# Step sizes spread over the partitions two groups at a time, from a DRAM copy that is written by four transfers, in an audio tower kernel

## The chip, the cores and the metric

The kernel runs on one core of a Trainium2 chip. The metric is the device time of one execution in microseconds, as the median of several runs.

## What is computed

```python
def reference(x, ...):
    h = tok(x, W, pos_embed)              # patches of 64 samples, stride 32: 249 tokens of 128 channels, 16 sequences
    h = h + attn(layernorm(h), ...)
    h = h + ffn(layernorm(h), ...)        # 8 experts, the best 2 for each token
    return h

def attn(x, A, D_skip, WB, bB, WC, bC, Wdt, bdt, Wlin, blin, Wdec, bdec):
    y = x
    for i in range(2):
        dt = softplus(y @ Wdt[i] + bdt[i])                       # step sizes, 128 channels
        Bm, Cm = y @ WB[i] + bB[i], y @ WC[i] + bC[i]            # 16 states
        a = exp(dt[..., None] * A[i])                            # decay, 128 channels x 16 states
        b = (dt * y)[..., None] * Bm[:, :, None, :]
        h = linear_scan(a, b)                                    # h[t] = a[t] * h[t-1] + b[t]
        out = einsum('bldn,bln->bld', h, Cm) + D_skip[i] * y
        y = relu(out) @ Wlin[i] + blin[i]
    return y @ Wdec + bdec
```

## The kernel before

The 16 sequences make 8 tiles of 2 sequences, 498 tokens each, with the channels on the partitions. With 2 layers that is 16 slots, one after the other. The order in which tiles and layers take the slots is written out in `run_slots` (lines 221 to 240): two tiles alternate, so that one slot's scans run while the next slot's inputs are prepared. Slots 5 to 12 or so come from a hardware loop, the others are written out.

**A slot.** 128 channels x 16 states are 2048 rows of a scan, 16 groups of 128 partitions. A group holds 8 channels, each repeated for 16 states. `group(i)` (line 246) is (i mod 4) * 4 + i // 4: one group from each quarter of the channels in turn. For each group i:

- SyncE (SP) has the step sizes dt of the 8 channels copied to 128 partitions, `spread_steps`, lines 332 to 339. They are read from DRAM as a broadcast, into buffer `spreadt[i % 8]` (AHEAD = 8), and raise the semaphore `steps_in[i % 8]`. Before that SP waits until the exponential of group i - 8 is done (`exp_done`), which frees the buffer.
- ScalarE (ACT) waits for that semaphore and makes the decay, exp(A * dt), line 673 in a buffer of 4. It may be up to four groups ahead of the scan.
- TensorE (PE) spreads dx = dt * y over 128 partitions by a matmul from `S_dx` into PSUM, line 1339.
- VectorE (DVE) multiplies this by B (the drive, line 958) and scans (line 979).
- GpSimd (POOL) multiplies two groups' states by C (line 459), and PE sums over the states (line 1238).

**The next slot's inputs.** ACT makes softplus in four steps; DVE makes dt (`step`, line 846) behind scan 4. SP writes dt to the DRAM tensor `steps` at i == 12 (`keep_steps`, lines 326 to 330), behind the issue of spread 12, and issues spreads 13 to 15 behind it. POOL makes dx and its low part, ACT its high part. After the slot's last spread SP copies these into `S_dx` by four transfers (`place_dx`, lines 341 to 351); the last of them waits for `steps_kept`, and only then comes the next slot's first spread. SP works strictly in order. At the start of the program `keep_steps(0, 0)` runs before the slots, and SP waits for `steps_kept` before the first spread (lines 353 to 356).

```python
            def keep_steps(x, par):
                ready = fixed(x + 1)
                sp.wait_ge(dt_done, ready)
                sp.dma_start(steps[par], dt[:].rearrange("p (b t) -> p b t", b=PER_TILE)).then_inc(steps_kept, 16)
```

When the scans are over, 70 blocks of 128 routed tokens go through the experts (PE lines 1401 to 1461), and the results are summed.

Of the kernel before, what the change touches and what calls it, by code (L numbers as in the profile page):

```python
# [16 lines left out]
AHEAD = 8  # L17
# [18 lines left out]
def audio_tower(nc, x_rows, w_tok, pos, a_cols, w_dt, w_b, w_c, w_lin, w_dec, vecs, w_r, b_r, w_up, w_down,  # L36
                spread, gather, eye, before, small, places, out):
    f32, f32r, bf16, i32 = mybir.dt.float32, mybir.dt.float32r, mybir.dt.bfloat16, mybir.dt.int32
    queue = nc.dram_tensor("queue", (QUEUE_ROWS, ROW), f32, kind="Internal").ap()
    steps = nc.dram_tensor("steps", (2, CHANNELS, PER_TILE, LENGTH), f32, kind="Internal").ap()  # L40
    results = nc.dram_tensor("results", (TOP * RESULT, CHANNELS), f32, kind="Internal").ap()
    ALU, ACT, AX = mybir.AluOpType, mybir.ActivationFunctionType, mybir.AxisListType

    with ExitStack() as ctx:
# [49 lines left out]
        S_dx = [sb(f"S_dx{p}", [128, 2, TOK], f32r) for p in range(2)]  # L94
        spreadt = [sb(f"spreadt{k}", [128, PER_TILE, LENGTH]) for k in range(AHEAD)]
        decay = [sb(f"decay{k}", [128, PER_TILE, LENGTH]) for k in range(4)]
# [84 lines left out]
        steps_kept, rep_dx = sem("steps_kept"), sem("rep_dx")  # L181
        steps_in = [sem(f"steps_in{k}") for k in range(AHEAD)]
        exp_done, b_done, scan_done = sem("exp_done"), sem("b_done"), sem("scan_done")
# [62 lines left out]
        def group(i):  # L246
            return (i % 4) * 4 + i // 4
# [57 lines left out]
        def _(sp):  # L305
# [20 lines left out]
            def keep_steps(x, par):  # L326

                ready = fixed(x + 1)
                sp.wait_ge(dt_done, ready)
                sp.dma_start(steps[par], dt[:].rearrange("p (b t) -> p b t", b=PER_TILE)).then_inc(steps_kept, 16)  # L330

            def spread_steps(h, par, i):

                freed = fixed(16 * h + i - (AHEAD - 1))
                if not (early(h, 1) and i < AHEAD):
                    sp.wait_ge(exp_done, freed)
                of = steps[par][GCH * group(i):GCH * group(i) + GCH, :, :].rearrange("j b t -> j (b t)")
                sp.dma_start(spreadt[i % AHEAD][:].rearrange("p b t -> p (b t)"),
                             of.unsqueeze(0).to_broadcast([STATES, GCH, TOK])).then_inc(steps_in[i % AHEAD], 16)

            def place_dx(x, par):
# [6 lines left out]
                sp.dma_start(S_dx[par][64:128, 0, :].bitcast(f32), dx_lo[0:64, :].bitcast(f32)).then_inc(s_in[0], 16)  # L348
                kept = fixed(16 * (x + 1))
                sp.wait_ge(steps_kept, kept)  # L350
# [4 lines left out]
            sp.dma_start(S_dx[0][64:128, 0, :].bitcast(f32), dx_lo[0:64, :].bitcast(f32)).then_inc(s_in[0], 16)  # L355
            sp.wait_ge(steps_kept, 16)

            def slot(h, layer, after, project, embed, route=(None,) * 4):
                par = parity_of(h, layer)
                for i in range(GROUPS):  # L360
                    spread_steps(h, par, i)
                    if early(h, 1) and i == 1:
                        sp.dma_start(S_dx[0][0:64, 1, :].bitcast(f32), dx_lo[64:128, :].bitcast(f32)).then_inc(s_in[1], 16)
                    if project and i == 12:
                        keep_steps(project[0], 1 - par)
                if project:
                    place_dx(project[0], 1 - par)
# [148 lines left out]
        def _(act):  # L516
# [149 lines left out]
            def slot(h, layer, after, project, embed, route=(None,) * 4):  # L666
                at = place(h, layer)
                par = parity_of(h, layer)
                for i in range(GROUPS):
                    act.wait_ge(steps_in[i % AHEAD], 16 * (2 * h + i // AHEAD + 1))  # L670
                    if not (early(h, 1) and i < 4):
# [134 lines left out]
        def _(dve):  # L806
# [34 lines left out]
            def step(x):  # L841

                dve.wait_ge(zlog_done, x + 1)
                if not early(x, 1):
                    dve.wait_ge(steps_kept, 16 * x)
                nc.vector.scalar_tensor_tensor(out=dt[:], in0=zpre[:], scalar=0.0, in1=zexp[:], op0=ALU.max,
# [669 lines left out]
```

## Time and profile before

| | |
|---|---|
| median of 3 runs | 742.68 us |
| lowest, highest | 739.88, 743.37 us |
| the profiled execution | 742.0 us |
| its span in the trace | 740.2 us |
| granted TensorE clock, mean share of full speed | 0.824 |
| DMA packets | 70608, 105.25 MB |

The trace's times count from the start of the span. In the rows, "idle before <-releaser" is the time that the engine stood still ahead of an instruction and what ended it. A transfer's row on SP's queue (SPq) is the time that SP needed to issue it, not the transfer itself.

### The profile page before, as it was taken

To read this page: it belongs to the slowest core of one execution; us is meant where nothing else is said; L and a number is where in the kernel's file an instruction comes from. 1 tells how busy PE (TensorE), PEld (TensorE's weight loads), DVE (VectorE), ACT (ScalarE), POOL (GpSimd) and SP (SyncE) were. 2 spreads that over 40 slices of the span, in tenths; PEclk is the share of its full clock that TensorE was granted. 3 is DMA by queue.
4 is the path that set the end of the run, shared out by engine and by line. 5 is a ranking of instruction groups with operands and counts; after the bars stand their busy time and mean duration, and the time that the engine had idled before them with its cause. 6 is when DMAs were issued, how large, how long until landed. Compare 5 with 4: busy or idle time off the path is not lost. (4 is left out here: it accounts for less than half of the span.)

```text
span 740.2 us, 12608 instructions
## 1 busy us (share of the span) xinstructions
PE 536.9 (73%) x2610; PEld 287.6 (39%) x2611; DVE 577.4 (78%) x1148; ACT 404.0 (55%) x816; POOL 493.7 (67%) x424
## 2 busy tenths in 40 slices
PE   5466854987888678687687777658569977999920
PEld 3121221323233223223222322212249966999910
DVE  3188999899999999999999999598835433444438
ACT  3163754766566666576476554545346644666600
POOL 0037667566598789879869958586855566667653
PEclk8575986898877898797799767868779999999975
DMA  8876674865866748568486485448022222222245
GB/s 235 212 192 147 166 180 113 233 155 125 205 148 180 182 119 234 130 169 207 110 218 170 134 213 153 110 109 207 19 47 60 68 70 70 67 63 58 63 147 198
DMA packets 70608, 105.25 MB, mean 142 GB/s; under 512 B 13865, under 2 KB 64910, under 8 KB 70320
## 3 DMA queue, kind: packets, MB, share of 16 engines
q1 hardware_dynamic: 60368, 91.15, 49.1%
q0 software_dynamic: 7584, 9.18, 4.3%
q10 hardware_dynamic: 2624, 4.58, 1.8%
q8 instruction: 10, 0.16, 0.1%
q14 instruction: 22, 0.18, 0.1%
HBM read 81.15 MB, written 15.98 MB: 131 GB/s over the span
## 5 line engine op out<-in xcount | busy, mean ns | idle before, releaser
L459 POOL TENSOR_TENSOR hc_all<-state_all,C 128x996 f32<-128x996 f32 x128 | 272.1, 2127 | 147.1 <-DVE state_all L979 107.0
L979 DVE TENSOR_TENSOR_SCAN state_all<-decay,psum 128x498 f32<-128x498 f32 x256 | 300.6, 1177 | 2.3 <-ACT decay L673 1.9
L673 ACT ACTIVATE decay<-spreadt,acol 128x496 f32<-128x496 f32 x256 | 178.9, 705 | 126.5 <-DMA spreadt<-steps 81.2
L1339 PE MATMUL psum<-S_dx,spreadr 128*128 128x498 f32 x256 | 164.2, 656 | 94.1 <-DVE state_all L979 47.5
L958 DVE TENSOR_TENSOR psum<-psum,B 128x498 f32<-128x498 f32 x256 | 168.6, 663 | 23.9 <-PE psum L1339 23.1
L1339 PEld LDWEIGHTS psum<-S_dx,spreadr 128*128 128x128 f32 x256 | 56.3, 224 | 237.6 <-DVE state_all L979 138.9
L486 POOL DMA_INDIRECT results<-hT,goes_now x70 | 69.4, 992 | 47.1 <-issue 25.8
L1238 PE MATMUL psum<-hc_all,gath 128*32 128x498 f32 x512 | 89.3, 781 | 14.1 <-POOL hc_all L459 13.9
L438 POOL DMA_INDIRECT queue<-staged,seats x64 | 83.1, 1299 | 24.4 <-issue 12.8
L1419 PE MATMUL psum<-moe_all,hc_all 128*128 x560 | 77.9, 283 | 10.2 <-DVE hc_all L1084 9.9
L1093 DVE TENSOR_TENSOR hT<-psum,moe_all 128x128 f32<-128x128 f32 x70 | 20.4, 292 | 79.2 <-DMA results<-hT,goes_now 74.5
L1409 PE MATMUL psum<-hT,hc_all 128*128 128x128 f32 x560 | 76.3, 280 | 0.7 <-ACT hT L741 0.7
L1419 PEld LDWEIGHTS psum<-moe_all,hc_all 128*128 128x128 f32 x560 | 68.8, 194 | 15.4 <-issue 14.5
L1409 PEld LDWEIGHTS psum<-hT,hc_all 128*128 128x128 f32 x560 | 70.1, 196 | 2.0 <-issue 1.0
L756 ACT COPY hc_all<-moe_all 128x516 f32 x70 | 43.5, 622 | 49.3 <-DVE hc_all L1084 46.2
L1084 DVE TENSOR_SCALAR hc_all<-psum,hc_all 128x128 f32<-128x128 f32 x140 | 42.3, 343 | 6.5 <-PE psum L1409 3.6
L746 ACT ACTIVATE hc_all<-psum,hc_all 128x128 f32<-128x128 f32 x140 | 44.1, 370 | 0.9 <-PE psum L1409 0.9
L1197 PE MATMUL psum<-Y,wdt 128*128 128x498 f32 x32 | 28.4, 986 | 7.5 <-DVE Y L839 6.4
L1238 PEld LDWEIGHTS psum<-hc_all,gath 128*32 128x32 f32 x512 | 11.6, 124 | 51.6 <-POOL hc_all L459 31.5
L1255 PE MATMUL psum<-wr,xn 128*128 128x8 f32 x64 | 16.0, 378 | 12.6 <-DVE xn L870 12.6
L741 ACT COPY hT<-psum 128x128 f32<-128x128 f32 x70 | 18.3, 262 | 10.1 <-PE psum L1403 9.5
L1229 PE MATMUL psum<-Y,dskip 128*32 128x498 f32 x128 | 22.9, 797 | 0.4 <-ACT act_y L584 0.4
(177 smaller groups left out, 615.7 us busy)
## 6 DMA issues: line engine op xcount, KB each, us to landing
spreadt<-steps SPq DMA_DIRECT2D x256, 249.0 KB, 5.3
xg<-queue SPq DMA_DIRECT2D x70, 64.5 KB, 1.9
steps<-dt SPq DMA_DIRECT2D x16, 249.0 KB, 2.6
S_dx<-dx_lo SPq DMA_DIRECT2D x32, 124.5 KB, 2.3
S_dx<-dx_hi SPq DMA_DIRECT2D x30, 124.5 KB, 2.3
moe_all<-w_down SPq DMA_DIRECT2D x1, 2560.0 KB, 22.2
moe_all<-w_up SPq DMA_DIRECT2D x1, 2064.0 KB, 12.5
moe_all<-results SPq DMA_DIRECT2D x8, 256.0 KB, 6.5
```

The lines of the kernel that those rows point to most:

```text
L438: nc.gpsimd.indirect_dma_start(out=queue, out_offset=bass.IndirectOffsetOnAxis(ap=seats[0:n, j, k:k + 1], axis=0), in_=staged[0:n, j, k, : ...
L459: nc.gpsimd.tensor_tensor(hc_all[:, (i % 8) * TOK:(i % 8 + 2) * TOK].rearrange("p (g n) -> p g n", g=2), state_all[:, i % 4:i % 4 + 2, :], ...
L486: nc.gpsimd.indirect_dma_start(out=results, out_offset=bass.IndirectOffsetOnAxis(ap=goes_now[b][:], axis=0), in_=ysb[b][:], in_offset=None ...
L673: nc.scalar.activation(decay[i % 4][:, :, 1:LENGTH], spreadt[i % AHEAD][:, :, 1:LENGTH], ACT.Exp, scale=acol[:, layer, group(i):group(i) + ...
L746: ins = nc.scalar.activation(hid[b][:, f, :], up_out(b, f), ACT.Relu, bias=up_w[b][:, HIDDEN + f:HIDDEN + f + 1])
L756: nc.scalar.copy(up_w[b][:], up_all[:, bass.ds(e, 1), :].rearrange("p e n -> p (e n)")).then_inc(up_copied, 1)
L958: nc.vector.tensor_tensor(bank(DX + i % 4), bank(DX + i % 4), B[par][:], ALU.mult).then_inc(b_done, 1)
L979: nc.vector.tensor_tensor_scan(state[i % 4], decay[i % 4][:].rearrange("p b t -> p (b t)"), bank(DX + i % 4), 0.0, ALU.mult, ALU.add).then ...
L1238: ins = nc.tensor.matmul(psum[32 * quad:32 * quad + 32, NSUM * BANK:NSUM * BANK + TOK], gath[:, group(i) % 4, :], hc[i % 8][:], start=Fals ...
L1339: nc.tensor.matmul(bank(DX + i % 4), spreadr[:, g % 8, :], S_dx[par][:, g // 8, :], start=True, stop=True).then_inc(rep_dx, 1)
L1409: ins = nc.tensor.matmul(up_out(b, f), up_w[b][:, 128 * f:128 * (f + 1)], xT[b][:], start=True, stop=True)
L1419: ins = nc.tensor.matmul(bank(4 + b, 128), hid[b][:, f, :], down_all[:, bass.ds(e, 1), 128 * f:128 * (f + 1)].rearrange("p e n -> p (e n)" ...
```

## The change

The DRAM tensor `steps` gets another layout: for each of 8 pairs of groups, 8 channels, 2 groups, 498 tokens. The two groups of a pair (i and i + 1, i even) lie one behind the other for each channel, so that each partition's piece of the spread is 3984 bytes long, where it was 1992. dt is written into this layout by four transfers, one for each quarter of the channels (32 partitions). Each has 4 blocks of 8 rows on the DRAM side. One spread is issued for two groups, at even i, into two adjacent buffers; it waits for the exponential of group i - 7, and there are four semaphores `steps_in` where there were eight. The size of the buffers is the same. Waits on `steps_kept` count 64 for each dt where they counted 16.

```diff
@@ -37,7 +37,7 @@
-    steps = nc.dram_tensor("steps", (2, CHANNELS, PER_TILE, LENGTH), f32, kind="Internal").ap()
+    steps = nc.dram_tensor("steps", (2, GROUPS // 2, GCH, 2, TOK), f32, kind="Internal").ap()
@@ -92,7 +92,8 @@
-        spreadt = [sb(f"spreadt{k}", [128, PER_TILE, LENGTH]) for k in range(AHEAD)]
+        spread_all = sb("spread_all", [128, AHEAD, PER_TILE, LENGTH])
+        spreadt = [spread_all[:, k, :, :] for k in range(AHEAD)]
@@ -179,7 +180,7 @@
-        steps_in = [sem(f"steps_in{k}") for k in range(AHEAD)]
+        steps_in = [sem(f"steps_in{k}") for k in range(AHEAD // 2)]
@@ -327,16 +328,18 @@
                 sp.wait_ge(dt_done, ready)
-                sp.dma_start(steps[par], dt[:].rearrange("p (b t) -> p b t", b=PER_TILE)).then_inc(steps_kept, 16)
+                quarters = steps[par].rearrange("(b u) j v n -> u v b j n", u=2)
+                for a in range(4):
+                    sp.dma_start(quarters[a // 2, a % 2, :, :, :], dt[32 * a:32 * a + 32, :]).then_inc(steps_kept, 16)
 
             def spread_steps(h, par, i):
 
-                freed = fixed(16 * h + i - (AHEAD - 1))
+                freed = fixed(16 * h + i - (AHEAD - 2))
                 if not (early(h, 1) and i < AHEAD):
                     sp.wait_ge(exp_done, freed)
-                of = steps[par][GCH * group(i):GCH * group(i) + GCH, :, :].rearrange("j b t -> j (b t)")
-                sp.dma_start(spreadt[i % AHEAD][:].rearrange("p b t -> p (b t)"),
-                             of.unsqueeze(0).to_broadcast([STATES, GCH, TOK])).then_inc(steps_in[i % AHEAD], 16)
+                of = steps[par][i // 2, :, :, :].rearrange("j v n -> j (v n)")
+                for_two = spread_all[:, i % AHEAD:i % AHEAD + 2, :, :].rearrange("p g b t -> p (g b t)")
+                sp.dma_start(for_two, of.unsqueeze(0).to_broadcast([STATES, GCH, 2 * TOK])).then_inc(steps_in[i % AHEAD // 2], 16)
@@ -346,19 +349,20 @@
-                kept = fixed(16 * (x + 1))
+                kept = fixed(64 * (x + 1))
                 sp.wait_ge(steps_kept, kept)
...
-            sp.wait_ge(steps_kept, 16)
+            sp.wait_ge(steps_kept, 64)
...
                 for i in range(GROUPS):
-                    spread_steps(h, par, i)
+                    if i % 2 == 0:
+                        spread_steps(h, par, i)
@@ -667,7 +671,7 @@
-                    act.wait_ge(steps_in[i % AHEAD], 16 * (2 * h + i // AHEAD + 1))
+                    act.wait_ge(steps_in[i % AHEAD // 2], 16 * (2 * h + i // AHEAD + 1))
@@ -842,7 +846,7 @@
-                    dve.wait_ge(steps_kept, 16 * x)
+                    dve.wait_ge(steps_kept, 64 * x)
```

SP's own order shows where the transfers stand. Before, from the first write of dt (line 330) over slot 0 to the S_dx transfers at its end:

```order
L330 DMA steps<-dt 128x498
L355 DMA S_dx<-dx_lo 64x498
L338 DMA spreadt<-steps 128x1x498 x2
L363 DMA S_dx<-dx_lo 64x498
L338 DMA spreadt<-steps 128x1x498 x11
L330 DMA steps<-dt 128x498
L338 DMA spreadt<-steps 128x1x498 x3
L345 DMA S_dx<-dx_hi 64x498
```

The same piece of SP's order now (dt's write is line 333, the spread line 342):

```order
L333 DMA steps<-dt 4x8x498 x4
L358 DMA S_dx<-dx_lo 64x498
L342 DMA spread_all<-steps 128x1x996
L367 DMA S_dx<-dx_lo 64x498
L342 DMA spread_all<-steps 128x1x996 x6
L333 DMA steps<-dt 4x8x498 x4
L342 DMA spread_all<-steps 128x1x996
L348 DMA S_dx<-dx_hi 64x498
```

The write of dt is four issues where it was one, and the spreads are half as many, each twice as long. The spread of group 13 has moved from behind the slot's write of dt to ahead of it, since it goes with that of group 12. The other engines' instructions stay in their places.

## Rows read from the trace of the kernel before

**Rows 1.** The page: busy time of engines, and the span in 40 slices.

```profile
PE 536.9 (73%) x2610; PEld 287.6 (39%) x2611; DVE 577.4 (78%) x1148; ACT 404.0 (55%) x816; POOL 493.7 (67%) x424
...
DVE  3188999899999999999999999598835433444438
```

**Rows 2.** The page, costliest groups: busy, mean ns | idle before, releaser.

```profile
L979 DVE TENSOR_TENSOR_SCAN state_all<-decay,psum 128x498 f32<-128x498 f32 x256 | 300.6, 1177 | 2.3 <-ACT decay L673 1.9
...
L958 DVE TENSOR_TENSOR psum<-psum,B 128x498 f32<-128x498 f32 x256 | 168.6, 663 | 23.9 <-PE psum L1339 23.1
```

**Rows 3.** Waits of the whole span: us in total, times, longest.

```profile
ACT decay L673 <- DMA spreadt<-steps: 81.2, 43, 7.5
...
PE psum L1339 <- DMA S_dx<-dx_lo: 46.3, 17, 5.2
...
DVE psum L958 <- PE psum L1339: 23.1, 15, 6.3
```

**Rows 4.** Timeline of SP, 300 to 312 us: start, us, engine, line.

```profile
305.61 0.46 SPq L348 DMA_DIRECT2D S_dx<-dx_lo  x1
...
307.24 5.07 SPq L338 DMA_DIRECT2D spreadt<-steps  x8
```

**Rows 5.** Timeline of all engines, slot 9's first groups.

```profile
310.86 0.71 ACT L673 ACTIVATE decay<-spreadt,acol 128x496 f32<-128x496 f32 x1 [4.03 <-DMA spreadt<-steps]
...
311.88 0.71 ACT L673 ACTIVATE decay<-spreadt,acol 128x496 f32<-128x496 f32 x1 [0.31 <-DMA spreadt<-steps]
...
312.62 1.18 DVE L979 TENSOR_TENSOR_SCAN state_all<-decay,psum 128x498 f32<-128x498 f32 x1
```

**Rows 6.** The same, slot 2.

```profile
101.89 0.71 ACT L673 ACTIVATE decay<-spreadt,acol 128x496 f32<-128x496 f32 x1 [7.11 <-DMA spreadt<-steps]
...
102.63 1.19 DVE L979 TENSOR_TENSOR_SCAN state_all<-decay,psum 128x498 f32<-128x498 f32 x1 [1.20 <-ACT decay L673]
```

**Rows 7.** The same, slot 15.

```profile
500.42 0.71 ACT L673 ACTIVATE decay<-spreadt,acol 128x496 f32<-128x496 f32 x1 [6.21 <-DMA spreadt<-steps]
...
501.16 1.19 DVE L979 TENSOR_TENSOR_SCAN state_all<-decay,psum 128x498 f32<-128x498 f32 x1 [0.67 <-ACT decay L673]
```

**Rows 8.** The same, slot 1.

```profile
70.94 0.71 ACT L673 ACTIVATE decay<-spreadt,acol 128x496 f32<-128x496 f32 x1 [7.46 <-DMA spreadt<-steps]
...
72.32 1.18 DVE L979 TENSOR_TENSOR_SCAN state_all<-decay,psum 128x498 f32<-128x498 f32 x1
```

**Rows 9.** Busy time by stretch: PE, PEld, DVE, ACT, POOL, PEclk, DMA share, GB/s.

```profile
307.00:321.00 14.00, 11.64 (x54) 4.05 (x54) 13.97 (x24) 8.25 (x14) 9.09 (x5) 0.81 0.97 244
```

**Rows 10.** Timeline of all engines, from dt's first write to the first scan.

```profile
30.10 0.34 SPq L330 DMA_DIRECT2D steps<-dt  x1
...
34.80 1.56 SPq L338 DMA_DIRECT2D spreadt<-steps  x2
...
38.98 0.71 ACT L673 ACTIVATE decay<-spreadt,acol 128x496 f32<-128x496 f32 x1 [0.60 <-DMA spreadt<-steps]
...
40.65 1.18 DVE L979 TENSOR_TENSOR_SCAN state_all<-decay,psum 128x498 f32<-128x498 f32 x1
```

**Rows 11.** The page, DMA issues: KB each, median us from issue to landing.

```profile
spreadt<-steps SPq DMA_DIRECT2D x256, 249.0 KB, 5.3
...
steps<-dt SPq DMA_DIRECT2D x16, 249.0 KB, 2.6
S_dx<-dx_lo SPq DMA_DIRECT2D x32, 124.5 KB, 2.3
...
spread_in<-spread SPq DMA_DIRECT2D x1, 512.0 KB, 3.9
```

**Rows 12.** Timeline of SP, 316 to 331 us.

```profile
321.62 0.32 SPq L330 DMA_DIRECT2D steps<-dt  x1
322.05 2.06 SPq L338 DMA_DIRECT2D spreadt<-steps  x3
329.04 0.50 SPq L345 DMA_DIRECT2D S_dx<-dx_hi  x1
```

## The prediction, made before the changed kernel ran

> **What bounds the kernel now.** I began with the page's busy times and its 40 slices: VectorE is busy 577.4 us, the most of any engine, and at eight tenths or more from the third slice to the 29th but for one [rows 1]. That stretch is the scan stage, 16 slots of 16 groups. The costliest groups give one group's price: a scan of 1177 ns and a drive of 663 ns, so some 1.8 us a group and 28 to 31 us a slot [rows 2]. A change to transfers therefore moves the time only where VectorE would have to wait for it.
>
> The table of waits says how often that happens. ScalarE waits 81.2 us in 43 pieces for step sizes, so it looks like a large prize; but VectorE waits for ScalarE's exponentials only 1.9 us in 2 pieces. Its other wait, 23.1 us, is for TensorE, which in turn waits 46.3 us for the transfers of dx_lo [rows 3]. The reader should see that ScalarE absorbs the step sizes' lateness with its lead over the scan, and that only the two pieces reach the bound.
>
> Where does ScalarE wait? The boundary of two slots shows it. SP issues the first dx_lo piece at 305.61, the second behind it, and only then, at 307.24, the next slot's spreads [rows 4]. The first exponential starts at 310.86, after 4.03 us of waiting, the second at 311.88, and the scan that needs the first starts at 312.62 [rows 5]. The exponential was over at 310.86 + 0.71 = 311.57, so 1.05 us of slack is left. This slot stands for eleven: nine have 1.05 to 1.5 us, two have 2 us or more. Four more are shorter, and the start of the program is the last: slots 2 and 15 have none (101.89 + 0.71 = 102.60 against 102.63; 500.42 + 0.71 = 501.13 against 501.16), slot 1 has 0.67 (71.65 against 72.32), slot 3 in the same way 0.57, the start 0.96 (39.69 against 40.65) [rows 6 to 8, 10].
>
> **The spreads.** 256 transfers of 249 KB become 128 of 498 KB; SP's issue falls by 128 times about half a microsecond, but in the bursts SP isn't late, the engines are: from 307 to 321 us they are 0.97 busy and move 244 GB/s [rows 9]. So this saving is costed at nothing. What matters is the landing. Today the first group can go on when its own 249 KB are in. Afterwards it waits for its neighbour's too. Call the extra time e. The second single lands 1.02 us behind the first (311.88 against 310.86) [rows 5], and if bytes rule, e is that: 1.03 us. The least is the rate at which dt is written: 249 KB land after 2.6 us and 124.5 KB after 2.3, so 0.6 us is the part for 249 KB and 2.0 the fixed part; a pair would take 1.2 us where the single took 1.03, and e is 0.17. The nearest row by direction and length of run is the load of spread_in, DRAM to SBUF in 4096-byte runs: 512 KB in 3.9 us, less 2.0 fixed, is 1.9 us, or 1.85 for 498 KB, so e = 0.82 [rows 11]. I take that. The Trainium skill (DMA: Bandwidth & Descriptors, "Anatomy of one DMA") fits a transfer as about 2.0 us plus its bytes over 436 GB/s. By it a further 255,000 bytes are 0.58 us, an estimate, which would make the whole sum 2.5 us instead of the one below; the 1.02 us between two landings here speaks against it for this broadcast source.
>
> Where slack covers e it costs nothing, which is so in eleven slots. Slots 2 and 15 pay 0.82 - 0.03 = 0.79 each, slot 1 pays 0.15, slot 3 pays 0.25. Together 1.98 us. If the cover were gone in the eleven, each would pay what e exceeds its slack by (rival A).
>
> Within a slot, the second group of a pair is ready with the first, so the odd groups gain and the even ones are e late. A buffer pair is freed by the later of two exponentials, a lead of 7 groups instead of 8; at 1.8 us each it is 12 us against a latency of 5.3 [rows 2, 11]. Nothing.
>
> **dt's write.** One issue becomes four. In the steady slots: dt is issued at 321.62, the next spreads follow at 322.05, and what needs the written dt (the last dx_lo piece and the next slot's spreads) is issued after dx_hi, which goes at 329.04 [rows 12]. Three more issues of 0.32 us put the last pair back by 1 us; its exponentials are 7 groups of 1.8 us, some 12 us, off. Hidden. The VectorE step that overwrites dt waits for the write of one slot before, a whole slot away. Hidden.
>
> At the start there is no cover: dt is issued at 30.10, and the first spread goes only when it is in DRAM, at 34.80 [rows 10]. SP waits for the write in any case, and three more issues of 0.34 us lie beside that wait, so they cost nothing. The transfers themselves may. The trace before shows no transfer whose DRAM side starts with so few blocks. If each quarter is dealt over all engines, the delay is 0. If its outermost dimension of 4 decides, four of the sixteen engines carry all 249 KB, four times the 0.6 us derived above: +1.8 us. At the broadcast's rate it is four times 1.03, +3.1 us. I take 1.8, because each quarter starts with 4 blocks on the DRAM side, which is the one thing that changed in kind, and writing rows are the nearest. The Trainium skill (DMA: Bandwidth & Descriptors, "Why a DMA increments its semaphore by 16 and not by 1") states that the number of engines is the largest up to 16 that divides the slowest dimension of both sides. With 4 blocks against 32 partitions that is 4, the same 1.8 us.
>
> The start then pays 1.8 + 0.82 - 0.96 = 1.66 us, and nothing behind it runs on a clock of its own, so all of it is kept.
>
> **Sum.** 1.66 + 1.98 = 3.64 us on the profiled execution's 742.0 us (span 740.2 and 1.8 around it): **745.6 us**. That execution lies 0.7 below the median of the three runs, 742.68, so the forecast is 0.4% above the median. A measurement of this kernel can tell about 0.5% from no change (3.7 us); the forecast lies just inside. The mixture-of-experts stage after the scans keeps every instruction and isn't touched.
>
> **The rivals.**
> A, the pair outlasts the slack: slower. Point of decision: e above 1.05 us. If a 3984-byte piece read by 16 states at once is served worse per byte, or queues behind the dx_lo pieces, e might be 1.5. Then the start pays 2.3, slots 2 and 15 1.5 each, slots 1 and 3 0.8 and 0.9, and the nine about 0.3 each: 9.7 us, 751.7. For it: ScalarE already waits at every slot's start. Against it: no row has a broadcast costing more than 1.03 us for 249 KB.
> B, both costs at their upper rows (e = 1.03, dt +3.1): start 3.2, slots 2 and 15 1.0 each, slots 1 and 3 0.8 together: 6 us, 748.0. This also is the case in which the runs are cut in two again and the change doesn't do what it says. For it: the same source is read, in the same order of addresses.
> C, both at their lower rows (e = 0.17, dt +0): 0.3 us, 742.3, no change.
> D, faster. Half as many runs leave the engines free earlier, and the dx pieces land sooner. VectorE's 23.1 us behind TensorE come from these [rows 3]; a quarter of a microsecond in each of 15 boundaries with the 1.9 us of exposed exponentials would give 5.6 less 1.6 at the start, so 738. Against it: the spreads of a slot have long drained when dx_lo is issued (the last goes at 322.05 to 324.11, dx_hi at 329.04 and dx_lo behind that) [rows 12], and what stands exposed is the first landing, which a pair can't bring forward.
>
> **How the numbers follow.** The forecast 0.42, A 0.14, B 0.20, C 0.17, D 0.07. The range takes in B with A's lower part and C with some of D: 741.0 to 749.5. Slower by over 0.5% is A, B and the part of the forecast's scatter that reaches over 746.4, 0.06: 0.40. Faster by over 0.5% is D: 0.07. The rest, 0.53, is within.
>
> **What would show it.** The first scan near 42.3 us instead of 40.65, and the first spread issued near 36.6 instead of 34.80. At slot starts, the first exponential 4.4 to 4.9 us behind the pair's issue where it was 3.6 to 4.1, and the second directly behind it without a wait; the scans of slots 1, 2, 3 and 15 with idle time in front released by the exponential, VectorE's wait for it up from 1.9 to some 5.5 us, and VectorE's wait for TensorE near 23. The forecast is wrong if the first scan is not later (dt's write), if the first exponential is late by under 0.3 or over 1.05 us (e), or if waits appear in the middle of slots.

## The result, and the profile after

The change takes **751.58 us** (median of 4 runs, 747.36 to 753.27) where the kernel before takes 742.87 beside it (4 runs, 739.88 to 743.37). The ratio is **1.0122 [1.0089, 1.0156]**: slower by 8.7 us, outside the predicted range. The profiled execution took 753.27 us with a span of 751.4. Against the one of before that is 11.2 us of span, more than the medians differ.

The page of the change, busy times of engines and two of its 40 slices [rows 1 answers]:

```profile
PE 541.4 (72%) x2610; PEld 290.3 (39%) x2611; DVE 577.3 (77%) x1148; ACT 402.9 (54%) x816; POOL 493.9 (66%) x424
...
DVE  2188989899999999999999998398835533444438
```

VectorE works as long as before, 577.3 us against 577.4. All that was lost is idle time on it. One slice, the 26th, shows 3 where before had a 5.

The page, costliest groups (busy, mean ns of one | idle just before, releaser) [rows 2 answers], and the DMA issues [rows 11 answers]:

```profile
L983 DVE TENSOR_TENSOR_SCAN state_all<-decay,psum 128x498 f32<-128x498 f32 x256 | 300.7, 1177 | 7.4 <-ACT decay L677 6.0
...
L962 DVE TENSOR_TENSOR psum<-psum,B 128x498 f32<-128x498 f32 x256 | 168.4, 662 | 29.8 <-PE psum L1343 29.6
...
spread_all<-steps SPq DMA_DIRECT2D x128, 498.0 KB, 6.9
...
steps<-dt SPq DMA_DIRECT2D x64, 62.2 KB
S_dx<-dx_lo SPq DMA_DIRECT2D x32, 124.5 KB, 2.3
```

The waits of the whole span (us, times, longest) [rows 3 answers]:

```profile
ACT decay L677 <- DMA spread_all<-steps: 98.7, 36, 8.7
...
PE psum L1343 <- DMA S_dx<-dx_lo: 43.0, 16, 5.2
...
DVE psum L962 <- PE psum L1343: 29.6, 18, 9.8
...
DVE state_all L983 <- ACT decay L677: 6.0, 5, 2.1
```

ScalarE waits 17.5 us longer for step sizes. VectorE's wait for exponentials rises from 1.9 to 6.0 us, which the prediction had (5.5). Its wait for TensorE rises from 23.1 to 29.6 and its longest piece from 6.3 to 9.8, which it had not.

The five waits for exponentials, from the timeline: the start, slots 1, 2, 9 and 15 [rows 5 to 8, 10 answer].

```profile
29.57 2.69 SPq L333 DMA_DIRECT2D steps<-dt  x4
...
34.69 0.61 SPq L342 DMA_DIRECT2D spread_all<-steps  x1
...
39.80 1.31 ACT L677 ACTIVATE decay<-spread_all,acol 128x496 f32<-128x496 f32 x2 [2.50 <-DMA spread_all<-steps]
...
40.54 1.19 DVE L983 TENSOR_TENSOR_SCAN state_all<-decay,psum 128x498 f32<-128x498 f32 x1 [1.24 <-ACT decay L677]
...
73.00 1.19 DVE L983 TENSOR_TENSOR_SCAN state_all<-decay,psum 128x498 f32<-128x498 f32 x1 [0.48 <-ACT decay L677]
...
104.54 1.19 DVE L983 TENSOR_TENSOR_SCAN state_all<-decay,psum 128x498 f32<-128x498 f32 x1 [2.08 <-ACT decay L677]
...
309.81 6.82 SPq L342 DMA_DIRECT2D spread_all<-steps  x5
...
314.77 1.31 ACT L677 ACTIVATE decay<-spread_all,acol 128x496 f32<-128x496 f32 x2 [5.31 <-DMA spread_all<-steps]
315.60 1.19 DVE L983 TENSOR_TENSOR_SCAN state_all<-decay,psum 128x498 f32<-128x498 f32 x1 [0.18 <-ACT decay L677]
...
511.54 1.19 DVE L983 TENSOR_TENSOR_SCAN state_all<-decay,psum 128x498 f32<-128x498 f32 x1 [2.04 <-ACT decay L677]
```

They add to 6.02 us, 4.1 more than before. In slot 9 the first exponential starts 4.96 us behind its pair's issue (before 3.62: 310.86 less 307.24), and both exponentials go back to back. Over the slots the medians are 4.91 and 3.65, so the pair lands **e = 1.26 us** later.

The start's 1.24 us of this made no later start: the first scan comes at 40.54, before at 40.65. So some 3 us lie in the slots. From the first scan of each slot on the timeline the rest can be placed (us, span of before and of the change):

```
                         before   change   difference
start to first scan        40.7     40.5      -0.1
slots 0 to 13             421.0    424.3      +3.3
slot 14                    39.5     46.7      +7.2
slot 15                    28.3     28.7      +0.4
behind the scans          210.7    211.2      +0.4
```

Of the 3.3 us in slots 0 to 13, the waits ahead of slots 1, 2 and 9 make 1.5. The rest is near the 1.3 us by which two executions of the kernel before differ there.

Slot 14 is long before the change too: the others take 28 to 32 us. Its length reaches to slot 15's first scan, so 2.04 - 0.67 = 1.4 us of its 7.2 are that scan's longer wait. The other 5.8 come in its first half. GpSimd at its beginning, before:

```profile
457.79 1.34 POOL L438 DMA_INDIRECT queue<-staged,seats  x1 [0.20 <-issue]
459.16 2.13 POOL L459 TENSOR_TENSOR hc_all<-state_all,C 128x996 f32<-128x996 f32 x1
464.78 1.34 POOL L438 DMA_INDIRECT queue<-staged,seats  x1 [3.49 <-DVE state_all L979]
466.15 4.20 POOL L459 TENSOR_TENSOR hc_all<-state_all,C 128x996 f32<-128x996 f32 x2
```

and with the change, with SP's burst of slot 14 over it:

```profile
459.91 26.80 SPq L342 DMA_DIRECT2D spread_all<-steps  x5
...
462.60 2.13 POOL L463 TENSOR_TENSOR hc_all<-state_all,C 128x996 f32<-128x996 f32 x1
...
471.38 1.34 POOL L442 DMA_INDIRECT queue<-staged,seats  x1 [6.65 <-issue]
472.75 4.20 POOL L463 TENSOR_TENSOR hc_all<-state_all,C 128x996 f32<-128x996 f32 x2
```

The 36th scatter of token rows to the experts' queue starts late, after 3.49 us of idling before and 6.65 now. It is not VectorE that it waits for, whose scans were over. The landings of the 35th scatter (one of the trace's rows, issued at 457.79 before and 461.24 now) give the reason: the last came at 463.84 and at 470.44, and the 36th begins 0.94 us behind it both times. A view of that one scatter says how long it was under way:

```profile
L442 POOL DMA_INDIRECT queue<-staged,seats x1: 1337/1337/1337, 461.2 to 461.2; - x1
...
DMA to landing us min/median/max: 9.2/9.2/9.2
```

That is 9.2 us, 6.05 before. Behind GpSimd wait TensorE and then VectorE. The change's timeline of both:

```profile
474.93 1.89 PE L1242 MATMUL psum<-hc_all,gath 128*32 128x498 f32 x8 [10.82 <-POOL hc_all L463]
...
477.57 0.68 DVE L962 TENSOR_TENSOR psum<-psum,B 128x498 f32<-128x498 f32 x1 [9.85 <-PE psum L1343]
...
480.05 2.00 PE L1222 MATMUL psum<-act_y,wlin 128*128 128x498 f32 x2 [0.64 <-DVE xn L874]
...
482.50 0.68 DVE L962 TENSOR_TENSOR psum<-psum,B 128x498 f32<-128x498 f32 x1 [2.60 <-PE psum L1343]
...
485.31 0.69 DVE L962 TENSOR_TENSOR psum<-psum,B 128x498 f32<-128x498 f32 x1 [1.04 <-PE psum L1343]
...
487.55 0.68 DVE L962 TENSOR_TENSOR psum<-psum,B 128x498 f32<-128x498 f32 x1 [0.46 <-PE psum L1343]
```

and the same places before:

```profile
468.33 1.89 PE L1238 MATMUL psum<-hc_all,gath 128*32 128x498 f32 x8 [5.45 <-POOL hc_all L459]
...
470.96 0.69 DVE L958 TENSOR_TENSOR psum<-psum,B 128x498 f32<-128x498 f32 x1 [6.27 <-PE psum L1339]
...
473.45 1.07 PE L1218 MATMUL psum<-act_y,wlin 128*128 128x498 f32 x2 [0.64 <-DVE xn L870]
...
474.78 0.69 DVE L958 TENSOR_TENSOR psum<-psum,B 128x498 f32<-128x498 f32 x1 [1.48 <-PE psum L1339]
```

VectorE's first gap grows by 3.6 us and its second by 1.1, and two more follow that before didn't have, 1.04 and 0.46. From the second on the cause is another: the pair of matmuls at 480.05 takes 2.00 us where it took 1.07. Busy time by stretch (PE, PEld, DVE, ACT, POOL, PEclk, DMA share, GB/s) of the change shows the granted clock:

```profile
474.90:484.00 9.10, 8.03 (x23) 2.20 (x23) 3.84 (x5) 2.96 (x5) 3.29 (x2) 0.50 0.24 63
484.00:496.00 12.00, 8.57 (x30) 4.31 (x28) 10.40 (x18) 8.37 (x15) 8.95 (x5) 0.88 0.28 66
```

and, of the kernel before:

```profile
468.00:478.00 10.00, 7.90 (x26) 2.15 (x26) 5.44 (x7) 4.50 (x8) 4.89 (x4) 0.76 0.20 47
```

After TensorE has idled for 10.82 us its clock is at 1.2 GHz (0.50) for the whole stretch from 474.90. Before, after 5.45 us of idling, the mean is 0.76: part of the stretch is at 1.2 GHz and part at 2.4. Whether the longer idling is what kept the clock down is taken up at experiment 13.

### The profile page after: what moved, and what is told of

The parts are those of the page before. It is cut to its first block and busy times, and to the rows that moved or that the text cites. A ratio compares the mean times of both kernels' runs of the same rounds, so it can differ in the third digit from the quotient of the medians.

```text
span 751.4 us, 12464 instructions
## 1 busy us (share of the span) xinstructions
PE 541.4 (72%) x2610; PEld 290.3 (39%) x2611; DVE 577.3 (77%) x1148; ACT 402.9 (54%) x816; POOL 493.9 (66%) x424
## 5 line engine op out<-in xcount | busy, mean ns | idle before, releaser
L677 ACT ACTIVATE decay<-spread_all,acol 128x496 f32<-128x496 f32 x256 | 176.6, 704 | 142.7 <-DMA spread_all<-steps 98.7
L962 DVE TENSOR_TENSOR psum<-psum,B 128x498 f32<-128x498 f32 x256 | 168.4, 662 | 29.8 <-PE psum L1343 29.6
L1242 PE MATMUL psum<-hc_all,gath 128*32 128x498 f32 x512 | 86.3, 757 | 19.6 <-POOL hc_all L463 19.4
L1233 PE MATMUL psum<-Y,dskip 128*32 128x498 f32 x128 | 21.2, 741 | 1.3 <-ACT act_y L588 1.2
```

The lines of the kernel that those rows point to most:

```text
L677: nc.scalar.activation(decay[i % 4][:, :, 1:LENGTH], spreadt[i % AHEAD][:, :, 1:LENGTH], ACT.Exp, scale=acol[:, layer, group(i):group(i) + ...
L962: nc.vector.tensor_tensor(bank(DX + i % 4), bank(DX + i % 4), B[par][:], ALU.mult).then_inc(b_done, 1)
L1242: ins = nc.tensor.matmul(psum[32 * quad:32 * quad + 32, NSUM * BANK:NSUM * BANK + TOK], gath[:, group(i) % 4, :], hc[i % 8][:], start=Fals ...
```

## The experiments

All ran against the kernel before on their chip (1 to 4, 5 to 8, 9 to 12 and 13 to 14 on one each). "Gap" is GpSimd's idle time ahead of the 36th scatter, "exp" VectorE's wait for exponentials; both and the slots are from each kernel's one profiled execution, the ratio from 6 to 12 runs (the change's in the second row from 4).

| | kernel | ratio [95%] | slots 0-13 | slot 14 | gap | exp |
|---|---|---|---|---|---|---|
| | before | 1 | 421.0 | 39.5 | 3.49 | 1.9 |
| | the change | 1.0122 [1.0089, 1.0156] | 424.3 | 46.7 | 6.65 | 6.0 |
| 1 | four_writes | 1.0025 [1.0002, 1.0048] | 420.9 | 39.5 | 3.65 | 1.6 |
| 2 | pair_wait | 1.0067 [1.0030, 1.0105] | 423.6 | 41.9 | 3.33 | 5.5 |
| 3 | dealt_writes | 1.0132 [1.0093, 1.0171] | 421.6 | 44.3 | 5.23 | 5.2 |
| 4 | change_again | 1.0141 [1.0104, 1.0179] | 423.9 | 44.9 | 5.02 | 6.8 |
| 5 | first_pair_split | 1.0092 [1.0056, 1.0128] | 421.3 | 45.0 | 6.45 | 3.4 |
| 6 | change_no_slot14_spreads | 1.0059 [1.0033, 1.0085] | 423.9 | 38.7 | 1.14 | 7.3 |
| 7 | before_no_slot14_spreads | 0.9976 [0.9949, 1.0004] | 422.4 | 36.9 | 1.16 | 1.7 |
| 8 | spreads_ahead | 1.0017 [0.9991, 1.0043] | 422.3 | 40.9 | 3.96 | 0 |
| 9 | split_and_short_slot14 | 1.0046 [1.0018, 1.0074] | 425.2 | 39.5 | 3.65 | 1.4 |
| 10 | change_own_rows | 1.0020 [0.9998, 1.0042] | 419.6 | 39.9 | 3.58 | 3.2 |
| 11 | before_own_rows | 0.9995 [0.9960, 1.0029] | 420.8 | 42.7 | 5.64 | 0.9 |
| 12 | before_again | one execution, 740.69 us | 422.3 | 39.5 | 3.66 | 1.4 |
| 13 | change_slot14_held | 1.0042 [1.0020, 1.0064] | 423.7 | 39.6 | 1.13 | 6.1 |
| 14 | before_slot14_held | 0.9938 [0.9908, 0.9968] | 418.8 | 37.1 | 1.16 | 1.8 |

**1, four_writes.** The change's layout and its four writes, but each group's step sizes in a transfer of their own.

```diff
-                for_two = spread_all[:, i % AHEAD:i % AHEAD + 2, :, :].rearrange("p g b t -> p (g b t)")
-                sp.dma_start(for_two, of.unsqueeze(0).to_broadcast([STATES, GCH, 2 * TOK])).then_inc(steps_in[i % AHEAD // 2], 16)
+                of = steps[par][i // 2, :, i % 2, :]
+                sp.dma_start(spreadt[i % AHEAD][:].rearrange("p b t -> p (b t)"),
+                             of.unsqueeze(0).to_broadcast([STATES, GCH, TOK])).then_inc(steps_in[i % AHEAD], 16)
```

> The change's layout in DRAM and its four writes of dt, but a spread for each group as before (1992-byte runs, eight semaphores, lead of 8 groups). Theory 1 (the change's loss comes from the pair's later landing at each slot's start): no loss here, ratio 0.998 to 1.003, VectorE waits for the exponentials about 2 us in all, first spread issued at 34.7 to 34.9 us since the write landed no later in the changed kernel. Theory 2 (the writes on few engines or SP's 2.2 us more for them per slot cost the time): ratio 1.006 or more, first scan later than 41.5 us. The GpSimd gap behind slot 13, which was 3.5 us before and 6.7 us in the changed kernel: 3 to 4 us if it goes with the long packets of the pairs, anywhere between if it is chance.

742.35 us, 1.0025, just clear of 1 by its interval. The whole price of the layout and the writes is a quarter of a per cent, and slots and gap stay as before. The writes do land later: in the slots the last landing is 5.2 us (median) behind the first issue, with one write 2.6.

**2, pair_wait.** The kernel before with a wait by pair: SP issues both singles at even i, when both buffers are free, as the change does its pair; both count on one semaphore, and ScalarE waits for 32.

```diff
+                for n in (i, i + 1):
+                    of = steps[par][GCH * group(n):GCH * group(n) + GCH, :, :].rearrange("j b t -> j (b t)")
+                    sp.dma_start(spreadt[n % AHEAD].rearrange("p b t -> p (b t)"),
+                                 of.unsqueeze(0).to_broadcast([STATES, GCH, TOK])).then_inc(steps_in[n % AHEAD // 2], 16)
...
-                    act.wait_ge(steps_in[i % AHEAD], 16 * (2 * h + i // AHEAD + 1))
+                    act.wait_ge(steps_in[i % AHEAD // 2], 32 * (2 * h + i // AHEAD + 1))
```

> One write and the old layout, but pairs as in the change: two transfers of 1992-byte runs are issued together, and ScalarE waits for both, buffers are freed by pairs. Theory 1 in its form 'waiting for the neighbour': the pair is complete about 1.05 to 1.2 us behind where the single was, VectorE's wait for the exponentials rises from 1.9 to 4 to 7 us, ratio 1.003 to 1.006. Theory 1 in its form 'long runs are served slower': the first exponential 4.6 to 4.7 us behind the issue instead of 4.9, the loss half or less of the change's. If the gap of GpSimd behind slot 13 comes from long packets it is 3 to 4 us here, and slot 14 is about 39.5 us long instead of 46.7.

746.92 us, 1.0067. The old layout and short runs, and yet the first exponential is 4.75 us behind the first issue and VectorE waits 5.5 us for exponentials in 7 pieces. Half of the change's loss is there with the waiting and issuing by pairs alone. Slot 14 grows only by 2.4 us, and the gap not at all. Of these 2.4 us, 0.9 are the first scan of slot 15, which waits 1.60 us instead of 0.67.

**3, dealt_writes.** The change with a layout in which a quarter of dt is 32 rows on the DRAM side instead of 4 blocks.

```diff
-    steps = nc.dram_tensor("steps", (2, GROUPS // 2, GCH, 2, TOK), f32, kind="Internal").ap()
+    steps = nc.dram_tensor("steps", (2, 2, GROUPS // 4, GCH, 2, TOK), f32, kind="Internal").ap()
```

> The change, with the DRAM layout's pairs put in another order so that each quarter of dt is written as 32 rows at one stride (all 16 engines can share it, where they had 4 blocks of 8). The term of the prediction for this (1.8 us at the start): the writes should land within 2.5 us of the last issue in the slots where the change's took 3 to 4, but the total stays within 0.2% of the change's, since the first spread of the program was not issued later in the changed kernel. If the writes on four engines were a hidden cost in the slots: 3 us or more faster than the change.

751.17 us, 1.0132, no better than the change beside it. Each quarter now has 16 landings in the trace instead of 5, and in the slots the last is 4.0 us behind the first issue instead of 5.6. That fits a write over few engines in the change, and undoing it gains nothing that can be measured.

**4, change_again.** The change itself with no edit, beside the first three.

> The change itself, for its spread between executions and a second trace. If slot 14's 7 us (39.5 us before, 46.7 in the changed kernel) belong to the change, slot 14 is again over 44 us and the ratio 1.012. If they are chance, slot 14 is anywhere from 39 to 47 us here, and what repeats is 3 to 5 us from the slots' starts.

751.71 us, 1.0141: the result repeats. Slot 14 is 44.9 us, the gap 5.02.

**5, first_pair_split.** The change, but each slot's first pair goes as two transfers with semaphores of their own.

```diff
+                if i == 0:
+                    for v in range(2):
+                        sp.dma_start(spreadt[v].rearrange("p b t -> p (b t)"),
+                                     steps[par][0, :, v, :].unsqueeze(0).to_broadcast([STATES, GCH, TOK])).then_inc(first_in[v], 16)
+                    return
```

> The change, but the first pair of each slot goes as two transfers of 1992-byte runs with a semaphore each, so that ScalarE starts when the first has landed. Theory 1 (part of the loss is the first pair's landing, 4.8 to 4.95 us instead of 3.65 behind its issue): first exponential again 3.6 to 3.9 us behind the issue, VectorE's wait for exponentials 2 to 3 us instead of 5 to 7, three to five us faster than the change, ratio 1.007 to 1.010. Theory 3 (the rest is slot 14, where GpSimd stops for 5 to 6.7 us instead of 3.5 while long packets fill the rings, and TensorE's clock falls behind that): slot 14 is still over 42 us. If all of the loss came from the first pair, the ratio is 1.000 to 1.003.

746.75 us, 1.0092: a third of change_again's loss is gone, though the two intervals overlap. The first exponential is 3.3 to 4.2 us behind its issue again, and slots 0 to 13 are down to 421.3. Slot 14 remains at 45.0 with a gap of 6.45. So there is a second cause, and it isn't the first pair.

**6 and 7, change_ and before_no_slot14_spreads.** The change, and the kernel before, without the spreads of slot 14 (its exponentials read what slot 13 left).

```diff
+                if isinstance(h, int) and h == SLOTS - 2:
+                    return
```

> The change, but slot 14's eight spreads are left out (its decays are made from the step sizes that lie in the buffers from the slot before), so that the queue is empty behind slot 13. Theory 3: GpSimd's gap behind the product of groups 12 and 13 of slot 13 (5.0 to 6.7 us with the change) shrinks to under 3 us, TensorE's idle gap at slot 14's start to under 5 us, and slot 14 to 39.5 us or less. If GpSimd's gap has nothing to do with the transfers, it stays at 5 us or more and slot 14 at 42 us or more.

> The kernel before with slot 14's sixteen spreads left out in the same way. Theory 3: GpSimd's gap falls from 3.5 us to the same length as in the changed kernel without them, under 3 us, and slot 14 is shorter than 39.5 us by as much or a little more. If the gap is a stop that needs no traffic: 3.3 to 3.7 us again, slot 14 39 us.

744.52 and 738.1 us. In both the 35th scatter's last landing comes earlier (29.0 us behind slot 13's first scan, 34.5 with the change, 31.3 before) and the 36th again starts 0.94 us behind it. The gap falls to 1.1 in both, and TensorE idles 5.3 and 3.0 us instead of 10.8 and 5.5. So slot 14's burst does hold the scatter up. But 1.0059 against 0.9976 is still 0.8% between change and before: this is the part outside slot 14's beginning. And slot 14 still takes 36.9 us in the kernel before without any burst in it, so most of what makes it longer than the others isn't the burst.

**8, spreads_ahead.** The kernel before with the next slot's first two spreads issued ahead of the wait for dx_lo.

```diff
+                for i in range(FIRST):
+                    spread_steps(x, par, i, freed=True)
                 sp.wait_ge(dxlo_done, ready)
```

> The kernel before, but the next slot's first two spreads are issued ahead of the wait for dx_lo (their buffers are free by then, the written dt has long landed). If the first landing at a slot's start is what the two exposed waits hang on: ScalarE's wait for step sizes falls from 81 us to under 45, VectorE's wait for exponentials from 1.9 to under 0.5 us, 1.5 to 3 us faster than before, ratio 0.996 to 0.999. If the spreads now delay the pieces of dx on the rings: VectorE's wait for TensorE grows from 23 us and the gain is gone, 1.000 to 1.005.

742.21 us, 1.0017, no gain. Slack at slot starts is 4 to 6 us and the wait for exponentials is 0, but that for TensorE is 25.0 us instead of 23.1. So taking this wait away from the kernel before gained nothing that can be measured. That VectorE then meets the next wait right behind it fits this, but isn't shown.

**9, split_and_short_slot14.** As 5, and all of slot 14's pairs as two transfers of 1992-byte runs.

```diff
+                if isinstance(h, int) and h == SLOTS - 2:
+                    for v in range(2):
+                        sp.dma_start(spreadt[i % AHEAD + v].rearrange("p b t -> p (b t)"),
+                                     steps[par][i // 2, :, v, :].unsqueeze(0).to_broadcast([STATES, GCH, TOK])).then_inc(steps_in[i % AHEAD // 2], 16)
+                    return
```

> As first_pair_split, and in slot 14 alone every pair goes as two transfers of 1992-byte runs. Theory 3 (the rest of the loss is GpSimd's wait, behind slot 13, for the landing of its 35th scatter, which the long packets of slot 14's spreads hold up, and what follows from it on TensorE): that landing comes 31.2 to 31.8 us after slot 13's first scan instead of 34.3, GpSimd's gap is 3.3 to 4 us instead of 6.45, slot 14 39.5 to 41 us instead of 45, ratio 1.001 to 1.005. If slot 14's length comes from something else in the change, slot 14 stays over 43 us.

743.77 us, 1.0046. Slot 14 is 39.5 and the gap 3.65, as before the change: with short runs the scatter is as late as it was, and not later. Step by step the ratio went 1.0141, 1.0092, 1.0046, each beside the kernel before on its own chip; the neighbours' intervals overlap, the first and the last don't. Slots 0 to 13 took 425.2 us in this one profile, 34.1 of them slot 1, in which VectorE waits 3.60 us for TensorE once. No other kernel here shows that, and its cause is open.

**10 and 11, change_own_rows and before_own_rows.** The spreads read 128 rows of their own from the input spread instead of 8 rows by 16 states each, so the scans don't use the step sizes. The two kernels differ from theirs in the tensor that is read as well as in the sharing.

```diff
-                sp.dma_start(for_two, of.unsqueeze(0).to_broadcast([STATES, GCH, 2 * TOK])).then_inc(steps_in[i % AHEAD // 2], 16)
+                sp.dma_start(for_two, spread.rearrange("p a b -> p (a b)")[:, 0:2 * TOK]).then_inc(steps_in[i % AHEAD // 2], 16)
```

> The change, with the spreads' source alone replaced: each partition reads 3984 bytes of a row of its own of an input of zeros and ones, instead of a row of dt that 16 partitions share (the scans then don't use the step sizes). If the shared rows make the packets slow: a pair's 3984-byte packets take under 200 ns where they took 275, the first exponential comes 3.0 to 3.8 us behind the first issue at slot starts instead of 4.9, GpSimd's gap is under 4 us, ratio 0.992 to 1.002. If long runs into SBUF are slow whatever they read: 260 ns or more, 4.7 us or more, ratio over 1.008.

> The kernel before with its 1992-byte spreads reading own rows in the same way. If sharing is what costs: the second group's exponential 0.65 to 0.8 us behind the first (SP's issue interval) instead of 1.03, ScalarE's wait for step sizes under 60 us instead of 81, ratio 0.990 to 0.998. If not: 1.0 us and 80 us as before.

742.0 and 742.02 us. Each packet of a spread takes, in the trace's DMA records (median ns):

```
                 shared rows   own rows
1992-byte runs       120           82
3984-byte runs       275          155
```

On its own rows the pair costs the kernel almost nothing (1.0020), with a gap of 3.58. The first exponential is 3.76 us behind the first issue with pairs and 3.15 with singles (medians), so e is 0.61 us here instead of 1.26. The shared source makes the pair dear: a run of 3984 bytes takes 275 ns where two of 1992 take 240. But before_own_rows has the shortest packets of all and a gap of 5.64, so packet time alone doesn't set the scatter's delay.

**12, before_again.** The kernel before with no edit, one execution.

> The kernel before for a second trace: slot 14 39 to 40.5 us long and GpSimd's gap 3.3 to 4 us, if these are the kernel's own; VectorE's waits within 3 us of the first trace's.

740.69 us. Slot 14 and gap are those of the first profile (39.5, 3.66), while the first scan is at 37.73 instead of 40.65: the start moves by 3 us between two executions of one kernel, slot 14 does not.

**13 and 14, change_ and before_slot14_held.** All work is done; in slot 14 SP waits, ahead of the spreads of group 2 and on, until GpSimd has made its product of slot 13's groups 12 and 13. The same two lines in both.

```diff
+                if isinstance(h, int) and h == SLOTS - 2 and i == 2:
+                    sp.wait_ge(hc_done, 16 * (SLOTS - 3) + 14)
```

> The change, all its work done, but in slot 14 SP holds the second and later pairs back until GpSimd has finished the product of groups 12 and 13 of slot 13 (28.8 us after that slot's first scan), so that the 35th scatter meets only one pair on the rings. Theory 3: the scatter lands 29.0 to 30.5 us after slot 13's first scan instead of 32.9 to 34.5, GpSimd goes on 0.94 us behind that landing, slot 14 is 37 to 40 us long instead of 44.9 to 46.7, and the kernel is 5 to 7 us faster than the change: ratio 1.004 to 1.008, what is left being the pairs' later landing in slots 0 to 13 and 15. If the scatter isn't held up by the transfers behind it, slot 14 stays at 44 us or more.

> The kernel before with the same hold for slot 14's third and later spreads. Theory 3: landing at 29.0 to 30.5 us instead of 31.3 to 31.5, slot 14 37 to 38.5 us instead of 39.5, 1 to 2.5 us faster than before, ratio 0.996 to 0.999, which would beat both kernels by an amount at the edge of what can be measured. If the later spreads reach the scans: slot 14 40 us or more, ratio 1.001 or more.

743.89 and **736.85** us; 0.9938 [0.9908, 0.9968] is faster than both kernels. GpSimd's timeline of change_slot14_held:

```profile
459.59 2.15 POOL L465 TENSOR_TENSOR hc_all<-state_all,C 128x996 f32<-128x996 f32 x1
462.87 1.34 POOL L444 DMA_INDIRECT queue<-staged,seats  x1 [1.13 <-issue]
464.23 4.21 POOL L465 TENSOR_TENSOR hc_all<-state_all,C 128x996 f32<-128x996 f32 x2
```

and the clock in its next stretches (columns as above):

```profile
462.00:474.00 12.00, 8.08 (x24) 2.23 (x23) 6.44 (x9) 4.71 (x8) 6.79 (x4) 0.64 0.92 222
474.00:484.00 10.00, 7.66 (x29) 3.98 (x27) 9.29 (x15) 7.67 (x14) 7.43 (x5) 0.98 0.27 70
```

The scatter lands 3.7 us behind its issue, the gap is 1.13, TensorE idles 2.9 us and is at 2.4 GHz for nearly all of the second stretch. Slot 14 is 39.6 us instead of 46.7. So the hold takes back the scatter's lateness in both kernels. What it leaves between them, 1.0042 against 0.9938, is 1.0%: most of the change's loss lies elsewhere.

The clock is a second matter. With the hold TensorE idled 2.89 us, and yet its clock was still at 1.2 GHz when the same pair of matmuls came:

```profile
470.48 2.00 PE L1224 MATMUL psum<-act_y,wlin 128*128 128x498 f32 x2 [0.28 <-DVE xn L876]
```

It takes 2.00 us, as in the change, and VectorE's second gap is 2.60 us again. In before_slot14_held, after 3.02 us of idling, it takes 1.07. In the 16 traces it was slow in all six with 6.57 us of idling or more, and in two of the ten with less (this one, and pair_wait with 5.07). Long idling went with the low clock each time, but it isn't the only thing that decides it.

## Why the prediction was wrong, point by point

The forecast was 0.4% above the median; it came to 1.2%. The experiments split the loss: the pair's wait 0.67% (pair_wait), layout and writes 0.25% (four_writes), and some 0.4 to 0.5% through slot 14, which short runs there take back (1.0092 to 1.0046). The difference between change and before falls by about as much, 0.2 to 0.6%, when both run without slot 14's spreads (0.83% between them instead of 1.2 to 1.4%) or both with the hold (1.0%). The three parts add to 1.4%, each with an uncertainty of about 0.3%. The split isn't clean, since pair_wait's 0.67% holds 2.4 us of slot 14 too. Three of the prediction's own signs of being wrong are there: the first scan is not later (40.54 against 40.65), the first exponential is late by more than 1.05 us, and waits appear inside a slot, slot 14.

- **What bounds the kernel: right.** VectorE's busy time stayed, and only idle time ahead of it came.
- **e = 0.82 us: mis-sized.** It measured 1.26, above the upper row of 1.03. The row of spread_in was the wrong neighbour, since it is not read by 16 states at once: shared 3984-byte runs take 275 ns, unshared ones 155. The working mixed two rates as well: it took a pair's time at one row's rate and subtracted a single's 1.03 us at another's. At spread_in's own rate the further 249 KB are 0.93 us, and at that of dt's write, the lower bound, 0.6 instead of 0.17. The Trainium skill (DMA: Bandwidth & Descriptors, "Anatomy of one DMA") goes by bytes over 436 GB/s, for transfers that GpSimd issues, and by that a pair costs the same from either source. The two packet times speak against it for the shared rows; with rows of their own e was 0.61 us, near the prediction's estimate of 0.58 by that page.
- **"Where slack covers e it costs nothing", eleven slots: held barely.** With e over 1.05 rival A's condition was met, yet the slots it charged 0.3 us each wait 0.18 in slot 9 and nothing elsewhere in the profiled execution. The exposed waits are the start 1.24, slot 1 0.48, slot 2 2.08 (0.9 more than before), slot 9 0.18, slot 15 2.04 (1.4 more). Together 4.1 us more than before, and 2.9 without the start, where the sum had 1.98 for the slots. Rival A named 751.7, close to the result, but by luck: its mechanism makes up 4.1 of the 11.2 us of span.
- **dt's write at the start, +1.8 us: misread, and too high in the profiled run.** The sum took the 4.70 us from dt's issue to the first spread, in the kernel before, as the wait for the write. SP's rows say otherwise. Here is its timeline, and under it the wait that its table of waits has there (us in total, times, longest). Before:

```profile
34.24 0.51 SPq L355 DMA_DIRECT2D S_dx<-dx_lo  x1
34.80 1.56 SPq L338 DMA_DIRECT2D spreadt<-steps  x2
...
SPq L355 <- DVE dx_lo L855: 3.8, 1, 3.8
```

  With the change:

```profile
33.72 0.54 SPq L358 DMA_DIRECT2D S_dx<-dx_lo  x1
...
SPq L342 <- DMA steps<-dt: 0.4, 1, 0.4
```

  Before, SP waits for dx_lo, issues that piece, and the spread follows with no wait for the write. With the change 0.4 us of wait for it appear, and the first spread is issued 5.12 us behind dt's first issue. In the seven other kernels with four writes of 4 blocks it is 4.73 to 7.57 us (7.57 in change_again). In those with one write it is 4.70 or 4.71 in six and 4.48 in before_own_rows, whether the last landing came 3.3 or 4.7 us behind the issue. That few engines carry a quarter fits the landings: 5 for each quarter, 16 for each once it had 32 rows.
- **dt's write in the slots, 0: right.** It lands 3.0 us later and nobody waits for it.
- **SP's issue, 0: right in kind, wrong in detail.** Three more issues were priced at 0.32 us each, and an issue took 0.58 to 0.77 (median 0.60). They lie in an idle stretch of SP.
- **VectorE's wait for TensorE near 23: wrong, and this is the step that failed.** It was 29.6 us. Inside slot 14 the change's four gaps make 13.95 us where two made 7.75 before, a term that the sum didn't have. The text costed the interior of a burst at "Nothing", by ScalarE's lead alone. It never asked what else is under way in the burst. GpSimd's scatters are, and at the beginning of slot 14 GpSimd waits for one to land. The page had the mark: before the change the longest wait of VectorE for TensorE was 6.3 us [rows 3], and slot 14 took 39.5 us where others take 28 to 32. The prediction passed over it. Not all of the mark was the burst's: without it or with the hold the slot took 36.9 and 37.1 us. But this is where the change's heavier burst was paid, 3.6 us by the scatter's later landing and some 2.6 us while TensorE's clock was low.
- **The mixture-of-experts stage, 0: right** (+0.4 us behind the scans).

**What stays open.** Why GpSimd waits for the 35th scatter's landing there; no wait of the program says so, and the only other scatter with a gap of over 1 us, the 49th, has waits of the program ahead of it. What else makes slot 14 some 6 us longer than slot 12 (30.7 us) even without the burst: VectorE still waits 5.3 us for TensorE there in before_slot14_held. Why the scatter is so late under the burst: the Trainium skill (DMA: Bandwidth & Descriptors, "Queues, rings and completion order") states that each engine alternates between its queues a packet at a time, by which longer runs of SP would hold a scatter up longer. The change agrees (9.2 us against 6.05), change_own_rows and before_own_rows don't (155 ns with a gap of 3.58, 82 ns with 5.64). And of the 4.5 us that before_slot14_held gains only some 2.4 lie in slot 14; the others are spread over slots 0 to 13, whose sums differ by 1.3 us between two executions of the kernel before.

## What to carry to other kernels

Joining transfers gained nothing here, even inside a burst: with each slot's first pair left as singles the kernel was still 0.9% slower (first_pair_split). Who joins them should at least leave the first one alone if an engine waits for it, since the consumer at the head pays for the neighbour's bytes. Before calling a change to one queue free, list what the other queues have in flight under it and which engine stands still for that; one unusual stretch (a slot of 39.5 us among slots of 30) is the place to look. Before pricing a wait, look at what ended it: the issue just ahead of it may have been the late one. Here, holding back a prefetch that wasn't needed yet, by one wait, made the kernel 0.6% faster (0.9938), where joining the transfers made it slower.

## What the runs showed of the hardware

- A DRAM row that 16 partitions read at once cost more per packet than rows of their own (in another tensor), and more than in proportion with its length: 120 and 275 ns shared, 82 and 155 ns unshared (1992 and 3984 bytes).
- GpSimd's 36th scatter started 0.94 us behind the last landing of the 35th in every kernel here, at landings from 29.0 to 34.5 us behind slot 13's first scan.
- After 10.82 us of idling TensorE's granted clock stayed at 1.2 GHz for all 9.1 us of the first stretch, and the same matmuls took 2.00 us instead of 1.07. They took 2.00 after 2.89 us of idling too (change_slot14_held), and 1.07 after 3.02 (before_slot14_held) and 5.45 (before).
- A transfer of a quarter of dt cost SP 0.58 to 0.77 us to issue, where the single one took 0.32 to 0.34.
